# Deformable convolution and mixture of experts on one core: ten patch places instead of eight, one buffer shared by three users, expert blocks spread over the groups

## The chip, the cores and the metric

One core of a Trainium2 chip. The metric is the device time of one execution in microseconds (us), as the median of several runs. All data are float32.

## The reference, cut to what matters

The input x has 4 images of 256 channels and 64x64 pixels. One layer is computed:

```
x = x + deform_conv(layernorm_over_channels(x))      # 3x3, 256 -> 256 channels
t = tokens(x)                                        # 16384 tokens of 256
t = t + moe(layernorm(t))                            # moe(u) = u + sum over 8 experts, top 2 of a router
x = image(t)
```

The deformable convolution first runs a small 3x3 convolution (27 outputs per pixel: 18 offsets, 9 masks). For each pixel and each of the 9 taps it then samples the normalised image at a shifted, fractional position, by a weighted sum of four neighbours, and multiplies the 9 samples with the weights. In the mixture of experts each token goes to its 2 best of 8 experts (256 -> 256, GELU, 256 -> 256), and the two results are weighted and summed.

## The kernel before, in words

The tokens are cut into 32 groups of 512 (8 rows of an image; 8 groups are one image). A group is 4 tiles of 128 tokens. The kernel is an unrolled software pipeline. Iteration i (called group i in this document) does at once:

- stage A on group i: x is brought from HBM, turned by TensorE so that tokens lie on partitions (line 1128), copied by ScalarE (632), normalised (830), turned back (1139), and written to a table in HBM (441);
- stage P on group i-2: offset convolution (1153), positions and weights of the samples;
- stage B on group i-8: 36 samples (4 tiles x 9 taps), worked through in 18 pairs, the steps j = 0 to 17. GpSimd issues one indirect DMA a sample (601), which gathers 128 patches of 4 KB into one place of the ring `patch`; ScalarE scales the first corner (691), three pairs ahead; VectorE adds the other three corners (914); TensorE transposes (1196), ScalarE copies (698), TensorE multiplies with the weights (1220). The group's x is fetched a second time into `xb` and added by TensorE (1214);
- stage M on group i-9: token norm, the router's turned rows `zT` (TensorE 1291, ScalarE 769, at steps 8 and 9), logits (1298, step 10), top 2, ranks (1310, 1313), and the Tanh of line 748 at step 16, which runs once in each group from 9 to 40 and so marks them in the trace;
- stage R on group i-10: 8 indirect DMAs scatter its tokens to the region of their expert in HBM (554). The groups are collected into ten chunks of 3, 4, 4, 4, 4, 4, 3, 2, 2, 2. Where a chunk ends, the block list is made and 4 more indirect DMAs fill the ends of the regions (561).

Stage A runs in groups 0 to 31, stage B in groups 8 to 39. Groups 0 to 7 have only A and P and are written as a prologue. From group 40 on only expert work is left.

The experts' work is cut into blocks of 128 tokens: 8 x n + 7 for a chunk of n groups, 326 in all. A block is fetched (489), transposed (1231), multiplied (1240, 1263) with ScalarE's copies and GELU between (717, 726, 733), summed on VectorE (948) and stored (495). `plan()` gives each block the step in which it begins (`BEGINS`): from the step in which its chunk is complete, two of every three steps before group 40, and one of three from there on. It then gives each group the iteration of its join (`JOINS`): 8 indirect DMAs collect the experts' rows (575), VectorE mixes them (1070, 1073), and in the iteration after (`W`) TensorE turns them (1332, 1335), ScalarE copies them to `outT` (788), and SP writes them out (512).

Each engine runs its own program in order, step by step; semaphores connect them. SP issues all direct DMAs in the order of its program: in step 0 x of group i, in step 7 the output, in step 10 the table rows, in step 16 `xb`, and block fetches and stores between. The ring `patch` has `GRING` = 8 places; GpSimd waits before a gather until VectorE has summed the sample that had the place (`s_samp`, line 600). `xa`, `zT` and `outT` are three buffers of 512 KB. In the prologue x lands in five buffers in turn (`xa`, `xb`, `outT` and the halves of `ygot`).

Of the kernel before, what the change touches and what calls it, by code (L numbers as in the profile page):

```python
# [11 lines left out]
PT = 128  # L12
C = 256
CC = C // PT
# [12 lines left out]
GRING = 8  # L27
# [10 lines left out]
AHEAD = 5  # L38
# [5 lines left out]
TOP = 2  # L44
# [43 lines left out]
def plan():  # L88


    begins, joins, step = [], [], -1
    last_b = FIRST[-1] + LAG_B
    for c, n in enumerate(CHUNKS):
        ready = (FIRST[c] + n - 1 + LAG_R + 1) * PAIRS
        for _ in range(BLOCKS[c]):
            step = max(step + 1, ready)
            while step % 3 == 2 if step // PAIRS < last_b else step % 3:
                step += 1
            begins.append(step)
        done = (step + (9 if step // PAIRS < last_b else 0) + PAIRS - 1) // PAIRS  # L100
        for _ in range(n):
            joins.append(max(done, joins[-1] + 1 if joins else 0))
    return begins, joins
# [15 lines left out]
def build(nc, groups, xg, conv_w, conv_b, off_w, off_b, router_w, w1, b1, w2, b2,  # L119
# [8 lines left out]
    with ctx:  # L128
        def sb(name, shape, dt=F32):
            return ctx.enter_context(nc.sbuf_tensor(name, shape, dt))  # L130
# [4 lines left out]
        def sem(name):  # L135
            return ctx.enter_context(nc.semaphore(name))
# [21 lines left out]
        def constant(name):  # L158
# [6 lines left out]
        xa = sb("xa", [PT, CC, GT])  # L165
# [32 lines left out]
        zT = sb("zT", [PT, CC, GT])  # L198
# [48 lines left out]
        outT = sb("outT", [PT, CC, GT])  # L247


        x_ahead = [xa[:], xb[:], outT[:]] + [  # L250
            ygot[:, k].rearrange("p t c -> p (t c)").rearrange("p (k n) -> p k n", k=CC) for k in range(TOP)]

        def place_of(a):
            return a % AHEAD if a < LAG_B else 0

        def xa_of(a):
            return x_ahead[place_of(a)]

        def uses_of(a):

            return sum(place_of(k) == place_of(a) for k in range(a + 1))
# [26 lines left out]
        s_xa = [sem(f"s_xa{i}") for i in range(AHEAD)]  # L288
# [139 lines left out]
        def _(sp):  # L428
            def bring_in(a):
                if a >= AHEAD:  # L430
                    sp.wait_ge(s_a_tok, 2 * (a - AHEAD + 1) if a < LAG_B else 2 * a)
                sp.dma_start(xa_of(a), xg[a]).then_inc(s_xa[place_of(a)], 16)
# [11 lines left out]
            def prepare():  # L444
# [27 lines left out]
                sp.wait_ge(s_a_tok, 2 * LAG_B)  # L472
                sp.dma_start(xb[:], xg[0]).then_inc(s_xb, 16)
                keep_table(LAG_B - 1)
# [3 lines left out]
            def body(i, on):  # L478
# [18 lines left out]
                for j in range(PAIRS):  # L497
                    if j == 0 and on["A"]:
                        bring_in(a)
# [9 lines left out]
                    if j == 7 and on["W"]:  # L509
                        o = JOINS.index(i - 1)  # L510
                        sp.wait_ge(s_o, CC * o + CC)
                        sp.dma_start(out[o], outT[:]).then_inc(s_out, 16)
# [107 lines left out]
        def _(act):  # L620
# [58 lines left out]
            def body(i, on):  # L679
# [60 lines left out]
                for j in range(PAIRS):  # L740
# [24 lines left out]
                    if j in (8, 9) and on["M"]:  # L765
                        cc = j - 8
                        act.wait_ge(s_zt_t, CC * m + cc + 1)
                        act.wait_ge(s_logit, count(m))
                        nc.scalar.copy(zT[:, cc], ps_n[:]).then_inc(s_zt, 1)
# [14 lines left out]
                    if j in (3, 5) and on["W"]:  # L784
                        o, cc = JOINS.index(i - 1), (j - 3) // 2
                        act.wait_ge(s_out, 16 * o)
                        act.wait_ge(s_o_t, CC * o + cc + 1)
                        nc.scalar.copy(outT[:, cc], ps_n[:]).then_inc(s_o, 1)
# [326 lines left out]
        def _(pe):  # L1115
# [3 lines left out]
            def turn_channels(a, q):  # L1119
                pe.wait_ge(s_xa[place_of(a)], 16 * uses_of(a))  # L1120
# [61 lines left out]
            def body(i, on):  # L1182
# [85 lines left out]
                for j in range(PAIRS):  # L1268
# [57 lines left out]
                    if j in (3, 5) and on["W"]:  # L1326
                        o, cc = JOINS.index(i - 1), (j - 3) // 2
# [74 lines left out]
```

## Time and profile before

| what | us |
|---|---|
| median of 3 runs | 2953.13 (2950.73 to 2955.36) |
| profiled execution, its time | 2944.54 |
| profiled execution, its span | 2942.7 |
| TensorE busy (matmuls) | 2543.9 |
| VectorE busy | 2139.5 |
| GpSimd busy | 1913.2 |
| ScalarE busy | 1484.7 |

The page of the profile comes from one execution. Its parts used here are the busy time of each engine, the strips of 40 slices, the idle time before groups of instructions with what ended it, and the DMA issues. Beside it the trace was asked for waits, windows and single instructions in order of time. PE is TensorE, PEld its weight loads, DVE VectorE, ACT ScalarE, POOL GpSimd, SP the engine that issues direct DMAs (its rows read SPq). An "issue" is a wait for nothing that the profile shows.

### The profile page before, as it was taken

What the parts mean: (1) busy time and instruction counts of PE and PEld (TensorE: products, weight loads), DVE (VectorE), ACT (ScalarE), POOL (GpSimd) and SP (SyncE); (2) the same over time, 40 slices, a digit from 0 to 9 for tenths busy, and PEclk for the clock granted to TensorE, in tenths of its full rate; (3) what the DMA queues carried; (4) which work ended last, traced back from release to release, by engine and by line L of the source; (5) the groups of instructions that cost most, each with busy time, mean ns of one, the idle gap of its engine ahead of it and who ended that gap; (6) DMA issues with size and microseconds to landing.
All of it is one profiled execution on the core that took longest, in us unless ns stands there. A gap on an engine that the chain in (4) does not pass through costs nothing.

```text
span 2942.7 us, 52851 instructions
## 1 busy us (share of the span) xinstructions
PE 2543.9 (86%) x14164; PEld 2060.5 (70%) x14164; DVE 2139.5 (73%) x6795; ACT 1484.7 (50%) x3547; POOL 1913.2 (65%) x1842
## 2 busy tenths in 40 slices
PE   5788878998799987999899998999889989999796
PEld 3466666776577775777677776777767777778564
DVE  4788886778777786787877778777877877777332
ACT  3454445554355544555455554555445555555453
POOL 2567776558766557666766667666777777775642
PEclk8899999999899999999999999999999999999897
DMA  5998988888988888999898889888899899997553
GB/s 166 347 342 325 332 283 303 293 300 276 327 312 306 292 281 302 318 321 314 298 314 313 305 312 332 312 306 304 293 316 317 311 338 322 339 326 242 175 183 103
DMA packets 344283, 868.08 MB, mean 295 GB/s; under 512 B 45869, under 2 KB 162741, under 8 KB 343865
## 3 DMA queue, kind: packets, MB, share of 16 engines
q0 software_dynamic: 193664, 684.44, 65.9%
q1 hardware_dynamic: 150328, 180.28, 18.6%
q8 instruction: 121, 1.98, 0.3%
q14 instruction: 170, 1.38, 0.1%
HBM read 723.90 MB, written 140.65 MB: 294 GB/s over the span
## 4 chain that ended last, share of the span: by engine, by line
PE 57%; DVE 13%; issue 9%; DMA 8%; POOL 7%; ACT 5%; ACTq 1%; SPq 0%; DVEq 0%; POOLq 0%
PE ps_conv L1220 19%; PE ps_y L1263 9%; PE ps_f L1240 9%; DVE samp L914 7%; DMA patch<-patch_table,idx_ring 7%; PE ps_m L1153 5%; POOL patch L601 5%; PE ps_t L1196 4%; PE ps_f L1231 2%; PE ps_n L1335 2%; ACT samp L691 2%; PE ps_n L1298 1%; POOL z_rows L554 1%; ACT hT L733 1%; DVE yout L948 1%
## 5 line engine op out<-in xcount | busy, mean ns | idle before, releaser
L914 DVE SCALAR_TENSOR_TENSOR samp<-patch,w_ring,samp 128x256 f32<-128x256 f32 x3456 | 1504.2, 478 | 415.4 <-ACT samp L691 411.8
L601 POOL DMA_INDIRECT patch<-patch_table,idx_ring x1152 | 1213.9, 1054 | 673.5 <-DVE samp L914 413.2
L1220 PE MATMUL ps_conv<-convw,sampT 128*128 128x256 f32 x4608 | 1139.7, 389 | 101.7 <-ACT sampT L698 101.4
L1220 PEld LDWEIGHTS ps_conv<-convw,sampT 128*128 128x128 f32 x4608 | 849.3, 195 | 211.6 <-ACT sampT L698 118.0
L691 ACT ACTIVATE samp<-patch,w_ring 128x256 f32<-128x256 f32 x1152 | 542.8, 512 | 335.9 <-DMA patch<-patch_table,idx_ring 317.1
L698 ACT COPY sampT<-ps_t 128x512 f32<-128x512 f32 x576 | 337.2, 585 | 336.6 <-PE ps_t L1196 334.2
L1263 PE MATMUL ps_y<-w2s,hT 128*128 x1304 | 347.2, 389 | 86.5 <-DVE yout L948 85.1
L1196 PE MATMUL ps_t<-ident,samp 128*128 128x128 f32 x2304 | 360.2, 280 | 39.1 <-DVE samp L914 39.0
L575 POOL DMA_INDIRECT ygot<-y_rows,yslot x256 | 278.4, 1088 | 155.5 <-DMA y_rows<-yout 79.6
L733 ACT ACTIVATE hT<-ps_f,b1s 128x128 f32<-128x128 f32 x596 | 186.8, 363 | 379.7 <-PE ps_f L1240 379.3
L1240 PE MATMUL ps_f<-zinT,w1e 128*128 128x128 f32 x2384 | 328.8, 281 | 52.0 <-ACT zinT L726 50.6
L1240 PEld LDWEIGHTS ps_f<-zinT,w1e 128*128 128x128 f32 x2384 | 301.1, 193 | 96.9 <-ACT zinT L726 90.5
L1196 PEld LDWEIGHTS ps_t<-ident,samp 128*128 128x128 f32 x2304 | 279.5, 145 | 116.8 <-DVE samp L914 53.9
L1263 PEld LDWEIGHTS ps_y<-w2s,hT 128*128 128x128 f32 x1304 | 237.7, 192 | 148.7 <-issue 122.0
L554 POOL DMA_INDIRECT z_rows<-z,slot x256 | 280.5, 1096 | 83.8 <-issue 76.7
L948 DVE SCALAR_TENSOR_TENSOR yout<-zin,ps_y 128x256 f32<-128x256 f32 x326 | 153.5, 471 | 103.0 <-PE ps_y L1263 102.9
L717 ACT COPY w1e<-w1s 128x512 f32 x326 | 205.2, 629 | 14.4 <-issue 14.0
L1153 PE MATMUL ps_m<-chan,offw 128*96 128x512 f32 x384 | 176.5, 599 | 0.0
L1231 PE MATMUL ps_f<-ident,zin 128*128 128x128 f32 x596 | 119.4, 283 | 37.0 <-ACT hT L733 34.8
L726 ACT COPY zinT<-ps_f 128x256 f32<-128x256 f32 x298 | 109.5, 367 | 15.8 <-PE ps_f L1231 14.9
L1231 PEld LDWEIGHTS ps_f<-ident,zin 128*128 128x128 f32 x596 | 70.1, 143 | 67.3 <-issue 64.9
L1153 PEld LDWEIGHTS ps_m<-chan,offw 128*96 128x96 f32 x384 | 62.6, 167 | 75.1 <-issue 72.6
(158 smaller groups left out, 1982.7 us busy)
## 6 DMA issues: line engine op xcount, KB each, us to landing
zin<-z_rows SPq DMA_DIRECT2D x326, 136.0 KB
y_rows<-yout SPq DMA_DIRECT2D x326, 128.0 KB
patch_table<-xt SPq DMA_DIRECT2D x96, 256.0 KB
patch<-patch_table,idx_ring POOLq DMA_INDIRECT x1152, 6.4
xb<-xg SPq DMA_DIRECT2D x34, 512.0 KB, 7.0
out<-outT SPq DMA_DIRECT2D x32, 512.0 KB
xa<-xg SPq DMA_DIRECT2D x26, 512.0 KB, 9.8
patch_table<-acc SPq DMA_DIRECT2D x16, 256.0 KB
```

The lines of the kernel that those rows point to most:

```text
L554: nc.gpsimd.indirect_dma_start(z_rows, bass.IndirectOffsetOnAxis(slot[:, r, choice, t:t + 1], 0), z[:, r % 2, t], None).then_inc(s_scat[r ...
L575: nc.gpsimd.indirect_dma_start(ygot[:, choice, t], None, y_rows[c], bass.IndirectOffsetOnAxis(yslot[:, o, choice, t:t + 1], 0)).then_inc(s ...
L601: nc.gpsimd.indirect_dma_start(patch[:, n % GRING], None, table, bass.IndirectOffsetOnAxis(idx_ring[:, g % RING, s:s + 1], 0)).then_inc(s_ ...
L691: nc.scalar.activation(samp[:, n % SRING], patch[:, n % GRING, 0:C], ACT.Copy, scale=w_ring[:, gg % RING, 0, s:s + 1]).then_inc(s_first, 1)
L698: nc.scalar.copy(sampT[:, j % TRING], ps_t[j % 2][:]).then_inc(s_sampT, 1)
L914: ins = nc.vector.scalar_tensor_tensor(samp[:, n % SRING], src, w_ring[:, g % RING, c, s:s + 1], samp[:, n % SRING], ALU.mult, ALU.add)
L1153: ins = nc.tensor.matmul(ps_m[0:96], offw[:, cc, ky].rearrange("p x o -> p (x o)"), src, start=(n == 0), stop=(n == 5))
L1196: ins = nc.tensor.transpose(ps_t[j % 2][:, h, cc], samp[:, (2 * j + h) % SRING, cc * PT:(cc + 1) * PT], ident[:])
L1220: ins = nc.tensor.matmul(dst, sampT[:, j % TRING, h, cc], convw[:, k, cc], start=False, stop=(k == TAPS - 1 and cc == CC - 1), skip_group_ ...
L1231: ins = nc.tensor.transpose(block_bank(b)[:, 0, cc], zin[:, b % ZRING, cc * PT:(cc + 1) * PT], ident[:])
L1240: ins = nc.tensor.matmul(block_bank(b)[:, 1, fc], w1e[:, b % WRING, cc, fc * PT:(fc + 1) * PT], zinT[:, b % WRING, cc], start=(cc == 0), s ...
L1263: ins = nc.tensor.matmul(ps_y[:], hT[:, b % HRING, fc], w2s[:, bass.ds(e, 1), fc].rearrange("p o c -> p (o c)"), start=(fc == 0), stop=(fc ...
```

## The change

- The ring of patches has ten places instead of eight.
- `xa`, `outT` and `zT` are one buffer, `shared`. In one group x of stage A is read from it in steps 0 and 1, the output passes through it from step 3, the router's turned rows are in it from step 8 to 10, and the next x is fetched into it from step 13 of the group before its use. For this ScalarE waits before its copy to `zT` until the last output DMA has landed, before its copy to `outT` until x has been turned and the logits are computed, and SP waits before fetching x until the logits are computed. The second half of the output is made in step 4 instead of 5, and the output DMA is issued in step 5 instead of 7.
- x of groups 0 to 7 lands in places 0 to 7 of the ring of patches, without a wait. x of group 8 and the first `xb` are fetched before the table rows of group 7, not after the expert weights.
- `plan()` spreads the blocks of a chunk evenly over the steps until the next chunk is complete, at least 1.5 steps apart. By this rule groups 13 to 16 get 8, 8, 8 and 7 blocks (before 12, 12, 7 and 0), groups 17 to 32 get 10, 10, 10 and 9 in each four (before 12, 12, 12 and 3). Groups 33 to 39 keep 12 each, and the steps of all blocks from group 33 on stay as they were. The joins are in groups 18, 19, 20 and 22 to 50; before they were in 16, 17, 18, 21 to 47, 49 and 50.

```diff
-GRING = 8
+GRING = 10
-AHEAD = 5
 def plan():
-    begins, joins, step = [], [], -1
+    begins, joins, step, at = [], [], -1, 0.0
     last_b = FIRST[-1] + LAG_B
+    ready = [(FIRST[c + 1] + LAG_R) * PAIRS for c in range(len(CHUNKS))] + [0]
     for c, n in enumerate(CHUNKS):
-        ready = (FIRST[c] + n - 1 + LAG_R + 1) * PAIRS
+        at = max(at, ready[c])
+        gap = max(1.5, (ready[c + 1] - at) / BLOCKS[c])
         for _ in range(BLOCKS[c]):
-            step = max(step + 1, ready)
-            while step % 3 == 2 if step // PAIRS < last_b else step % 3:
+            step = max(step + 1, int(at))
+            while step // PAIRS >= last_b and step % 3:
                 step += 1
+            at = max(at, step) + gap
             begins.append(step)
...
-        xa = sb("xa", [PT, CC, GT])
+        shared = sb("shared", [PT, CC, GT])
+        xa = outT = zT = shared
...
         def xa_of(a):
-            return x_ahead[place_of(a)]
+            return patch[:, a].rearrange("p (k n) -> p k n", k=CC) if a < LAG_B else xa[:]
...
             def bring_in(a):
-                if a >= AHEAD:
-                    sp.wait_ge(s_a_tok, 2 * (a - AHEAD + 1) if a < LAG_B else 2 * a)
-                sp.dma_start(xa_of(a), xg[a]).then_inc(s_xa[place_of(a)], 16)
+                if a > LAG_B:
+                    sp.wait_ge(s_a_tok, 2 * a)
+                    sp.wait_ge(s_logit, count(a - LAG_M))
+                sp.dma_start(xa_of(a), xg[a]).then_inc(s_xa[min(a, LAG_B)], 16)
...
-                sp.wait_ge(s_a_tok, 2 * LAG_B)
                 sp.dma_start(xb[:], xg[0]).then_inc(s_xb, 16)
+                bring_in(LAG_B)
                 keep_table(LAG_B - 1)
...
-                    if j == 0 and on["A"]:
-                        bring_in(a)
+                    if j == 13 and on["A"] and a + 1 < groups:
+                        bring_in(a + 1)
...
-                    if j == 7 and on["W"]:
+                    if j == 5 and on["W"]:
...
                         act.wait_ge(s_logit, count(m))
+                        act.wait_ge(s_out, 16 * sum(at < i for at in JOINS))
                         nc.scalar.copy(zT[:, cc], ps_n[:]).then_inc(s_zt, 1)
...
-                    if j in (3, 5) and on["W"]:
-                        o, cc = JOINS.index(i - 1), (j - 3) // 2
+                    if j in (3, 4) and on["W"]:
+                        o, cc = JOINS.index(i - 1), j - 3
                         act.wait_ge(s_out, 16 * o)
+                        act.wait_ge(s_a_tok, 2 * min(i + 1, groups))
+                        act.wait_ge(s_logit, ranked_by(i - 1))
                         act.wait_ge(s_o_t, CC * o + cc + 1)
...
-                    if j in (3, 5) and on["W"]:
-                        o, cc = JOINS.index(i - 1), (j - 3) // 2
+                    if j in (3, 4) and on["W"]:
+                        o, cc = JOINS.index(i - 1), j - 3
                         pe.wait_ge(s_ct, o + 1)
```

## Rows read from the trace of the kernel before

**Rows 1.** Page: busy us (share) of each engine; TensorE, its clock, DMA in tenths.
```profile
PE 2543.9 (86%) x14164; PEld 2060.5 (70%) x14164; DVE 2139.5 (73%) x6795; ACT 1484.7 (50%) x3547; POOL 1913.2 (65%) x1842
...
PE   5788878998799987999899998999889989999796
...
PEclk8899999999899999999999999999999999999897
```

**Rows 2.** ScalarE in order of time: Tanh marks of groups 12 and 16.
```profile
447.15 0.19 ACT L748 ACTIVATE th<-red 128x4 f32<-128x4 f32 x1
...
786.70 0.19 ACT L748 ACTIVATE th<-red 128x4 f32<-128x4 f32 x1
```

**Rows 3.** Windows: A:B us, length, busy us (instructions) by engine, granted clock, DMA share, GB/s.
```profile
230.90:300.60 69.70, 56.95 (x284) 46.55 (x284) 57.31 (x186) 31.73 (x69) 55.10 (x48) 0.93 0.88 314
...
368.70:447.10 78.40, 57.36 (x286) 45.09 (x284) 62.14 (x214) 31.95 (x68) 58.96 (x54) 0.91 0.82 288
447.10:786.70 339.60, 288.20 (x1570) 235.43 (x1570) 251.00 (x809) 166.05 (x395) 221.72 (x207) 0.94 0.85 295
531.00:615.90 84.90, 77.25 (x454) 64.29 (x453) 62.28 (x199) 46.30 (x116) 49.88 (x49) 1.00 0.87 299
699.50:786.70 87.20, 62.98 (x284) 48.62 (x284) 66.11 (x219) 31.88 (x69) 69.13 (x64) 0.86 0.83 287
786.70:1129.60 342.90, 304.15 (x1730) 249.03 (x1730) 257.42 (x825) 178.62 (x433) 216.31 (x212) 0.98 0.87 302
869.50:956.10 86.60, 80.63 (x470) 66.24 (x469) 65.79 (x207) 47.95 (x120) 54.68 (x54) 1.00 0.90 315
1041.70:1129.60 87.90, 67.23 (x366) 54.66 (x364) 64.82 (x219) 36.40 (x83) 57.70 (x55) 0.97 0.82 279
1129.60:1469.50 339.90, 305.43 (x1730) 250.27 (x1730) 263.82 (x841) 179.54 (x433) 231.71 (x226) 0.98 0.89 310
1469.50:1814.50 345.00, 308.94 (x1746) 251.36 (x1746) 263.98 (x841) 181.35 (x437) 236.73 (x231) 0.99 0.90 313
1814.50:2153.50 339.00, 304.58 (x1730) 247.80 (x1730) 260.78 (x829) 177.76 (x432) 230.12 (x226) 0.99 0.89 309
2153.50:2708.00 554.50, 508.87 (x3029) 433.57 (x3030) 429.31 (x1294) 306.00 (x755) 401.91 (x379) 0.99 0.91 320
```

**Rows 4.** Waits in 870 to 956 us: who <- whom: us in total, times, longest.
```profile
POOL patch L601 <- DVE samp L914: 21.5, 15, 4.0
```

**Rows 5.** Waits in 700 to 787 us.
```profile
ACT samp L691 <- DMA patch<-patch_table,idx_ring: 51.8, 29, 7.4
```

**Rows 6.** TensorE in order of time: first use of `xb` in groups 8 and 9.
```profile
111.93 0.65 PE L1214 MATMUL ps_conv<-ident,xb 128*128 128x128 f32 x2
...
173.39 0.41 PE L1214 MATMUL ps_conv<-ident,xb 128*128 128x128 f32 x2
```

**Rows 7.** SP in order of time, prologue: first `xb`.
```profile
81.66 0.34 SPq L473 DMA_DIRECT2D xb<-xg  x1
```

**Rows 8.** SP and ScalarE in order of time, group 18: output issued, `zT` copied.
```profile
912.53 0.34 SPq L512 DMA_DIRECT2D out<-outT  x1
...
924.00 0.59 ACT L769 COPY zT<-ps_n 128x512 f32<-128x512 f32 x1 [1.85 <-PE ps_n L1291]
```

**Rows 9.** Page, DMA issues: KB each, median us to landing.
```profile
xb<-xg SPq DMA_DIRECT2D x34, 512.0 KB, 7.0
...
xa<-xg SPq DMA_DIRECT2D x26, 512.0 KB, 9.8
```

**Rows 10.** Chain that ended last: start us, us, what, near the end.
```profile
2906.78 14.51 issue
```

**Rows 11.** GpSimd and VectorE in order of time, group 16.
```profile
720.03 7.17 POOL L548 TENSOR_TENSOR rs_b<-ve_b,minus_half 128x4 f32<-128x4 f32 x1
...
719.88 6.41 DVE L914 SCALAR_TENSOR_TENSOR samp<-patch,w_ring,samp 128x256 f32<-128x256 f32 x16
```

More of the change, by code:

```diff
@@ L196, in build @@
         dev = sb("dev", [PT, TILES])
-        zT = sb("zT", [PT, CC, GT])
         lg = sb("lg", [PT, TILES, E])
@@ L246, in build @@
         ygot = sb("ygot", [PT, TOP, TILES, C])
[L247 to L254, printed above, removed]
         def xa_of(a):
-            return x_ahead[place_of(a)]
-        def uses_of(a):
-            return sum(place_of(k) == place_of(a) for k in range(a + 1))
+            return patch[:, a].rearrange("p (k n) -> p k n", k=CC) if a < LAG_B else xa[:]
         def xt_of(a):
@@ L287, in build @@
         s_pad = sem("s_pad")
-        s_xa = [sem(f"s_xa{i}") for i in range(AHEAD)]
+        s_xa = [sem(f"s_xa{i}") for i in range(LAG_B + 1)]
         s_xb = sem("s_xb")
@@ L1119, in turn_channels @@
             def turn_channels(a, q):
-                pe.wait_ge(s_xa[place_of(a)], 16 * uses_of(a))
+                pe.wait_ge(s_xa[min(a, LAG_B)], 16 * (max(a - LAG_B, 0) + 1))
                 if a >= LAG_B:
```

## The prediction

> **What bounds the kernel now.** I read the page's busy times first: TensorE has matmuls in 86% of the span, no other engine over 73% [rows 1]. The strip shows where the other 14% lie: at the two ends and in single dips, and the granted clock dips with them [rows 1]. So I cut the span by groups. The Tanh of step 16 runs once a group, and from its marks [rows 2] come the windows [rows 3]. The reader is to see three kinds of group in them.
>
> A group with 12 blocks and a join takes 86.6 us, of which TensorE is busy 80.6 at full clock; without a join it is 84.9 [rows 3]. GpSimd waits there 21.5 us for VectorE to free places of the ring [rows 4], so gathers are early, and TensorE with its short handshakes sets the pace.
>
> A group with few or no blocks hardly takes less. Group 16 has none and needs 87.2 us for 63.0 us of TensorE, at a clock of 0.86; group 20 begins three and its window is 87.9 us with 67.2 us of TensorE [rows 3]. In group 16 ScalarE waits 51.8 us for gathers to land [rows 5]: the path of the patches sets the pace there. Group 12, without blocks or join, takes 78.4 us, and group 10 takes 69.7 [rows 3].
>
> Each four groups thus have three bound by TensorE and one bound by gathers. They take 342.9, 339.9, 345.0 and 339.0 us for groups 17 to 32, mean 341.7, with TensorE busy 304 to 309; groups 13 to 16 take 339.6 with 288.2 [rows 3]. The matmuls taken from the full groups could lie in the fourth, where TensorE idles.
>
> **The change, part by part.**
>
> *Spread blocks, groups 17 to 32.* I need the price p of one block in a group that TensorE bounds. Group 8, with neither blocks nor join, takes 173.39 - 111.93 = 61.5 us [rows 6]; 12 blocks make it 84.9 [rows 3], so p = 23.4 / 12 = 1.95 us. From below, group 10 as the block-free one (69.7 us, but bound by gathers): 15.2 / 12 = 1.27. From above, as if the block-free group needed only TensorE's busy 56.95 us: 27.95 / 12 = 2.33. I take 1.95, since group 8 is closest to a free-running group. The difference of busy times alone, 77.25 - 56.95 over 12, is 1.69 and lies inside.
>
> Three groups go from 12 to 10 blocks and one from 3 to 9. With joins they take 3 x (86.6 - 2p) + (86.6 - 3p). I add 2 us where the chunk ends, for its four extra indirect DMAs on GpSimd, of which part should show. That is 348.4 - 9p = 330.9 us, 10.8 less than 341.7. Four times: -43 us (ends: p = 1.27 gives -19, p = 2.33 gives -57).
>
> *Spread blocks, groups 13 to 16.* Blocks go from 12, 12, 7, 0 to 8, 8, 8, 7, and the first join leaves group 16. By the group without join: 3 x (84.9 - 4p) + (84.9 - 5p) = 339.6 - 17p. To it come 5 us, an estimate, for the wait at the first block of the first chunk, which stays (block list and fetch are as before), and 4 for the fills of group 16, together 348.6 - 17p = 315.4 us. Against 339.6 that is -24 us (ends -13 and -31).
>
> *Ring of ten.* In full groups GpSimd waits for places [rows 4], but the gathers are early anyway: 0. It acts where ScalarE waits for gathers. After the spread, those are groups 10, 11 and 12. Over the 61.5 us of group 8, group 10 and 12 have 8 and 17 us extra [rows 3, 6]; group 11 has the fewer, some 7. A ring 25% deeper hides part of a gather's time, but scatters and fills also cost GpSimd issue time, which no ring takes away. Ends: 0, and about 20 (most of what isn't issue time). I take -10. In groups 13 to 16 it is what lets the formula above hold.
>
> *Prologue.* x of groups 3 to 7 is issued in the same place of SP's program as before; the removed waits were not what it waited for: 0. Now x of group 8 is issued between `xb` at 81.66 us [rows 7] and the table rows of group 7, on which the first gather depends. It adds one issue, about 0.3 us as that of `xb` [rows 7], and 512 KB of traffic ahead of them, at 314 GB/s [rows 3] 1.7 us if it is all in the way. +1 us (0 to 2).
>
> *Shared buffer.* Each wait is taken against its window in group 18. The output DMA was issued at 912.53, the copy to `zT` was at 924.00 [rows 8]. Issued one step earlier (a step is 86.6 / 18 = 4.8 us), it has 11.5 + 4.8 = 16.3 us to land. A load of the same size takes 9.8 us in the median, `xb` 7.0 [rows 9]. So the wait of ScalarE should be over. Were it not, then ScalarE's next pair of copies, TensorE's transposes and all of VectorE's sums stand behind it. The outcome can't be below 0; I take 0. The wait before `outT` is for matmuls two steps earlier, and SP's wait in step 13 for logits of step 10: 0. x is fetched five steps (24 us) before its use. The output moved by one step puts the same matmuls into step 4 rather than 5: 0, within 1 us a group either way, which the ends below leave out as it has no sign.
>
> *Groups 33 to 39* keep their blocks, and TensorE is busy 508.9 of 554.5 us [rows 3]: 0.
>
> *Tail.* One more join lies after group 40, in group 48, and one fewer before. Its matmuls fall ahead of a gap of 14.5 us in which the chain waits for the last rows [rows 10]. +2 us (0 to 5).
>
> Sum: -43 - 24 - 10 + 1 + 2 = -74 us on the profiled execution's 2944.5 us, so 2870. The median of the runs is 8.6 us above that execution (2953.1), and I carry this over: 2879 us. The ends: -19 - 13 + 0 + 2 + 5 = -25, which is 2928; -57 - 31 - 20 = -108, which is 2845.
>
> **The rivals.**
>
> *A. TensorE's idle closes too.* For it: two blocks less a group loosen the handshakes, and the clock no longer dips. Against: groups 33 to 39 have the full clock and still 8% idle [rows 3]. If TensorE is busy 96% in groups 13 to 32, they take (288.2 + 1223.1) / 0.96 = 1574 us instead of 1706.4, -132; with -7 from the other terms 2814 us.
>
> *B. Gathers set the pace of the evened groups.* For it: the four groups end with a chunk whose fills, scatters and collects all go through GpSimd, which in group 16 is busy 69.1 of 87.2 us [rows 3] before the gap ahead of each issue. Against: GpSimd's 216 to 237 us in each 343 [rows 3] leave room if evenly used. Then groups 17 to 32 stay at 341.7 a four, 13 to 16 give 12 and the ring 5: -17 + 3 = -14, 2939 us.
>
> *C. GpSimd is held up behind longer runs of VectorE.* In group 16 a power of 4 columns on GpSimd took 7.17 us, from 720.03, while VectorE summed samples 16 times in a row for 6.41 us from 719.88 [rows 11]. With ten places VectorE can run 30 such sums (five pairs) without a new gather instead of 24: 30 x 0.40 = 12 us. If one such hold-up of 7 more us comes in each of half of the 20 groups 13 to 32 and is not covered, that is +70, and the gain is gone: 2950 us. Against: the same rows give GpSimd 21.5 us of slack a full group [rows 4].
> The Trainium skill states the cause, in SBUF — State Buffer, section "SBUF: two separate sides": VectorE and GpSimd share one port pair under an exclusive lock, a VectorE instruction with two SBUF inputs contends with a GpSimd instruction that reads SBUF, and the one that comes second blocks for the whole of the other. The trace agrees as far as the 7.17 us beside 6.41 us of sums go; by that rule a deeper ring only adds to such blocking.
>
> *D. Slower: the output DMA is late at the shared buffer.* One place: ScalarE's new wait in step 8. It costs nothing up to 16.3 us of landing time and each us beyond in all 21 groups that have both an output and a `zT` (19 to 21, 23 to 40). For it: stores share the queue with table rows and the block traffic, and no row gives the landing of a store under load. It decides the sign from 16.3 + 74 / 21 = 19.8 us. At 21 us it is +4.7 x 21 = 99: 2978 us. Against: the loads' 9.8 us [rows 9].
>
> **How the numbers follow.** Chances: forecast 0.59, A 0.10, B 0.16, C 0.06, D 0.09. The likeliest gives 2879 with its own range of 2845 to 2928. To hold 8 in 10 the range takes in B (2939) at the top and the half way to A at the bottom, 2838 to 2940; outside lie most of A, C and D, a good 2 in 10. A difference of 0.2% (6 us) is about what can be told from none. Faster by more: forecast, A and B, 0.85. Within: C, 0.06. Slower: D, 0.09.
>
> **What would show it.** Right: the windows of four groups between Tanh marks near 331 us with TensorE's busy unchanged (305), those of groups 13 to 16 near 315, seven groups 33 to 39 at 554, group 12 a few us below 78. ScalarE's wait for patches gone from group 16 and halved overall. Wrong: a wait of ScalarE's copy to `zT` for the output DMA (D), single GpSimd instructions of 10 us and more beside VectorE runs (C), ScalarE still waiting for patches in the evened groups (B), or four groups at 320 (A). A step in the chunk-end group that shows no fills' share would make my 2 us there wrong.

## The result and the profile after

The changed kernel takes 2771.1 us (median; 2762.61 to 2777.97), the kernel before 2952.9: a ratio of 0.938 (interval 0.936 to 0.941), 182 us less. I had forecast 74 us less. The sign was right, the size was not, and the time lies outside my range, which ended at 2838.

The page of the kernel after comes first: busy time, TensorE's and DMA's strips, two of its costliest groups (busy us, mean ns | idle before them), and three of its DMA issues (KB each, us to landing).

```profile
span 2776.1 us, 52938 instructions
PE 2497.0 (90%) x14164; PEld 2048.4 (74%) x14164; DVE 2132.3 (77%) x6795; ACT 1483.5 (53%) x3547; POOL 1946.6 (70%) x1842
PE   5688878999899999999999999999899999998896
...
PEclk8899999999999999999999999999999999999996
DMA  5989888999999998999999999999999999984653
...
L910 DVE SCALAR_TENSOR_TENSOR samp<-patch,w_ring,samp 128x256 f32<-128x256 f32 x3456 | 1498.4, 476 | 303.6 <-ACT samp L684 300.9
L594 POOL DMA_INDIRECT patch<-patch_table,idx_ring x1152 | 1253.5, 1088 | 466.3 <-issue 267.7
...
L684 ACT ACTIVATE samp<-patch,w_ring 128x256 f32<-128x256 f32 x1152 | 538.1, 512 | 193.0 <-DMA patch<-patch_table,idx_ring 187.7
...
xb<-xg SPq DMA_DIRECT2D x32, 512.0 KB, 6.8
out<-shared SPq DMA_DIRECT2D x32, 512.0 KB, 5.1
shared<-xg SPq DMA_DIRECT2D x24, 512.0 KB, 6.7
```

The dips of [rows 1] are gone: from the eighth slice on TensorE and its clock stand at nine tenths almost to the end, with a single eight here and there, and so does DMA up to its last five slices. TensorE's busy time also fell, by 47 us from 2543.9, with the same matmuls. The busy time holds short waits between matmuls, so it is not a measure of work alone. That matters below.

The windows after are cut at the Tanh of step 16, as [rows 3] are. The columns are length, busy us (instructions) of TensorE, its weight loads, VectorE, ScalarE, GpSimd, then granted clock, DMA share and GB/s. The first line is groups 13 to 16, the second groups 17 to 20, the third group 19 alone, then groups 21 to 24, 25 to 28, 29 to 32 and 33 to 39. The last is group 15, with 8 blocks and no join.

```profile
438.20:729.10 290.90, 267.30 (x1550) 225.77 (x1551) 245.34 (x799) 166.34 (x395) 211.97 (x196) 0.99 0.94 336
729.10:1037.90 308.80, 294.99 (x1706) 247.65 (x1705) 259.33 (x833) 176.53 (x428) 236.47 (x223) 0.98 0.95 341
881.90:958.10 76.20, 75.23 (x442) 62.42 (x441) 64.89 (x206) 45.45 (x112) 60.00 (x58) 1.00 0.96 347
...
1037.90:1349.40 311.50, 296.24 (x1734) 246.65 (x1732) 261.24 (x835) 179.07 (x435) 230.78 (x221) 1.00 0.93 337
1349.40:1661.90 312.50, 302.00 (x1746) 250.99 (x1746) 262.65 (x841) 180.27 (x438) 237.00 (x228) 0.99 0.94 341
1661.90:1975.10 313.20, 298.20 (x1730) 247.86 (x1730) 260.17 (x829) 177.78 (x432) 237.45 (x228) 0.99 0.94 335
1975.10:2529.30 554.20, 512.79 (x3056) 438.60 (x3057) 428.47 (x1296) 305.93 (x758) 398.72 (x379) 0.99 0.90 321
583.60:654.80 71.20, 67.41 (x400) 57.63 (x401) 59.80 (x194) 41.90 (x101) 53.22 (x49) 1.00 0.96 346
```

| stretch | before | forecast | after |
|---|---|---|---|
| start to the Tanh of group 9 | 230.9 | +1 | 229.2, -2 |
| groups 10 to 12 | 216.3 | -10 | 209.0, -7 |
| groups 13 to 16 | 339.6 | -24 | 290.9, -49 |
| groups 17 to 32 | 1366.8 | -43 | 1246.0, -121 |
| groups 33 to 39 | 554.5 | 0 | 554.2, 0 |
| group 40 | 33.0 | - | 33.2, 0 |
| last Tanh to the end | 201.7 | +2 | 213.7, +12 |

So the missing gain sits in two stretches, both of evened groups. Group 19, with 10 blocks and a join, takes 76.2 us, where I had 86.6 - 2 x 1.95 = 82.7. Between Tanh marks, group 20 (958.1 to 1037.9), in which a chunk ends, takes 79.8. In groups 17 to 32 the mean of the twelve other groups, called full below, is 77.5 us (85.4 before), that of the four in which a chunk ends 79.1 (85.5 before).

### The profile page after: what moved, and what is told of

Same layout as the page of the kernel before. It is cut to its first block, busy times and chain, and to the rows that moved or that the text cites. A ratio compares the mean times of both kernels' runs of the same rounds, so it can differ in the third digit from the quotient of the medians.

```text
span 2776.1 us, 52938 instructions
## 1 busy us (share of the span) xinstructions
PE 2497.0 (90%) x14164; PEld 2048.4 (74%) x14164; DVE 2132.3 (77%) x6795; ACT 1483.5 (53%) x3547; POOL 1946.6 (70%) x1842
## 4 chain that ended last, share of the span: by engine, by line
PE 61%; DVE 11%; DMA 8%; issue 7%; POOL 7%; ACT 4%; SPq 1%; ACTq 0%; DVEq 0%; POOLq 0%
PE ps_conv L1216 22%; PE ps_f L1236 8%; PE ps_y L1259 8%; DVE samp L910 6%; DMA patch<-patch_table,idx_ring 6%; PE ps_t L1192 6%; PE ps_m L1149 5%; POOL patch L594 4%; PE ps_n L1331 2%; PE ps_f L1227 2%; ACT samp L684 2%; PE ps_n L1294 1%; POOL z_rows L547 1%; DMA zin<-z_rows 1%; PE ps_n L1328 1%
## 5 line engine op out<-in xcount | busy, mean ns | idle before, releaser
L594 POOL DMA_INDIRECT patch<-patch_table,idx_ring x1152 | 1253.5, 1088 | 466.3 <-issue 267.7
L1216 PE MATMUL ps_conv<-convw,sampT 128*128 128x256 f32 x4608 | 1119.3, 384 | 27.3 <-ACT sampT L691 27.2
L1216 PEld LDWEIGHTS ps_conv<-convw,sampT 128*128 128x128 f32 x4608 | 838.8, 193 | 124.3 <-ACT sampT L691 32.9
L684 ACT ACTIVATE samp<-patch,w_ring 128x256 f32<-128x256 f32 x1152 | 538.1, 512 | 193.0 <-DMA patch<-patch_table,idx_ring 187.7
L1236 PE MATMUL ps_f<-zinT,w1e 128*128 128x128 f32 x2384 | 334.4, 284 | 70.1 <-ACT zinT L719 68.4
L568 POOL DMA_INDIRECT ygot<-y_rows,yslot x256 | 269.2, 1052 | 155.4 <-issue 69.2
L1149 PEld LDWEIGHTS ps_m<-chan,offw 128*96 128x96 f32 x384 | 61.9, 165 | 75.2 <-issue 71.9
```

Of the source, the lines that this page charges most:

```text
L568: nc.gpsimd.indirect_dma_start(ygot[:, choice, t], None, y_rows[c], bass.IndirectOffsetOnAxis(yslot[:, o, choice, t:t + 1], 0)).then_inc(s ...
L594: nc.gpsimd.indirect_dma_start(patch[:, n % GRING], None, table, bass.IndirectOffsetOnAxis(idx_ring[:, g % RING, s:s + 1], 0)).then_inc(s_ ...
L684: nc.scalar.activation(samp[:, n % SRING], patch[:, n % GRING, 0:C], ACT.Copy, scale=w_ring[:, gg % RING, 0, s:s + 1]).then_inc(s_first, 1)
L1149: ins = nc.tensor.matmul(ps_m[0:96], offw[:, cc, ky].rearrange("p x o -> p (x o)"), src, start=(n == 0), stop=(n == 5))
L1216: ins = nc.tensor.matmul(dst, sampT[:, j % TRING, h, cc], convw[:, k, cc], start=False, stop=(k == TAPS - 1 and cc == CC - 1), skip_group_ ...
L1236: ins = nc.tensor.matmul(block_bank(b)[:, 1, fc], w1e[:, b % WRING, cc, fc * PT:(fc + 1) * PT], zinT[:, b % WRING, cc], start=(cc == 0), s ...
```

## Experiments

The first theory, S in the texts on record, was that the spacing of the blocks loosens the handshakes of a group. Its rival G was that the gathers' ring does it. The medians stand beside the kernel before, 2952 to 2955 us in every set, with the interval of the ratio.

**Ring of eight places.**

```diff
-GRING = 10
+GRING = 8
```

> The changed kernel with a ring of eight places again. Theory S (even spacing of the blocks made the gain; a block that follows its neighbour by one step costs more than one that follows by two): eight places lose only where gathers set the pace, 10 to 40 us, 2780 to 2810 us, and a group of 10 blocks stays within 2 us of 76. Theory G (ten places let every group run denser): most of what the forecast missed goes, 2850 us or more, groups of 10 blocks at 80 us or more.

Measured: 2837.2 us, ratio 0.962 (0.959 to 0.964), 66 us above the changed kernel. The window is a group of 10 blocks and a join, the waits (who <- whom: us in total, times, longest) are of the same stretch.

```profile
829.10:907.30 78.20, 73.19 (x436) 62.07 (x435) 64.82 (x205) 44.10 (x108) 56.92 (x57) 1.00 0.94 333
...
POOL patch L594 <- DVE samp L910: 7.9, 9, 2.9
```

GpSimd waits 7.9 us in this group for places, but the group takes 78.2 us, still 4.5 under my 82.7. The chunk-end groups lose more (82.5 us in the mean against 79.1) than the full ones (79.3 against 77.5). Over the run ScalarE waits 257.6 us for gathers to land; it is 187.7 after and 317.1 before. The total lies between what the two theories expected, and neither holds alone: a part of the gain needs no ring, and a part needs it.

**Old plan with the new ring.** Only the function `plan()` is put back.

```diff
...
-        at = max(at, ready[c])
-        gap = max(1.5, (ready[c + 1] - at) / BLOCKS[c])
+        ready = (FIRST[c] + n - 1 + LAG_R + 1) * PAIRS
...
-            step = max(step + 1, int(at))
-            while step // PAIRS >= last_b and step % 3:
+            step = max(step + 1, ready)
+            while step % 3 == 2 if step // PAIRS < last_b else step % 3:
...
-            at = max(at, step) + gap
```

> The changed kernel with the old plan of the blocks (12, 12, 12, 3 in four groups), so ten places and the shared buffer alone. Theory S: groups of 12 blocks keep their 86.5 us, only groups of few blocks get faster by 5 to 15 us each, together 2880 to 2920 us. Theory G: groups of 12 blocks fall to 82 us or less, total under 2870 us.

Measured: 2931.3 us, ratio 0.993 (0.991 to 0.995). On the dense plan ring and shared buffer together are worth 22 us; what each brings there wasn't measured. Groups of 12 blocks and a join still take 86.6 to 87.7 us.

**New plan alone**, on the kernel before: eight places, separate buffers, x and output where they were.

```diff
...
-        ready = (FIRST[c] + n - 1 + LAG_R + 1) * PAIRS
+        at = max(at, ready[c])
+        gap = max(1.5, (ready[c + 1] - at) / BLOCKS[c])
...
-            step = max(step + 1, ready)
-            while step % 3 == 2 if step // PAIRS < last_b else step % 3:
+            step = max(step + 1, int(at))
+            while step // PAIRS >= last_b and step % 3:
...
+            at = max(at, step) + gap
```

> The kernel before with only the new plan of the blocks: eight places, separate buffers, output in steps 3 and 5. If the shared buffer and the moved output are neutral, it equals the run of the changed kernel with eight places within 10 us. If they gain, it is slower than that by more. Theory S says 2780 to 2810 us, theory G 2850 us or more.

Measured: 2856.7 us, ratio 0.969 (0.966 to 0.973). The plan alone brings 96 us, more than my sum for all parts. The way from before to after is now in three steps: plan -96, shared buffer with its earlier x and output -20 (to the ring-of-eight run), two more places -66. Ring and buffer without the plan bring 22, the whole change 182: the parts help each other by 64 us. The profiled executions show where each step of this way falls, in us:

| stretch | before | plan alone | and shared buffer | and ten places | forecast |
|---|---|---|---|---|---|
| groups 13 to 16 | 339.6 | 313.5 | 306.6 | 290.9 | 315.4 |
| groups 17 to 32 | 1366.8 | 1298.5 | 1281.2 | 1246.0 | 1324 |
| mean full group | 85.4 | 80.0 | 79.3 | 77.5 | - |
| mean chunk-end group | 85.5 | 84.6 | 82.5 | 79.1 | - |

TensorE's waits in groups 17 to 32 show why the ring counts on the new plan. The two lines are for the kernel before, the plan alone and the changed kernel, in this order; `yout` is VectorE's sum of a block, `zinT` ScalarE's copy of a block's transposed rows.

```profile
PE ps_y L1263 <- DVE yout L948: 42.6, 42, 2.4
PE ps_f L1240 <- ACT zinT L726: 26.2, 17, 3.0
...
PE ps_f L1243 <- ACT zinT L729: 68.3, 36, 4.7
PE ps_y L1266 <- DVE yout L951: 12.0, 14, 2.1
...
PE ps_f L1236 <- ACT zinT L719: 29.1, 21, 2.8
PE ps_y L1259 <- DVE yout L944: 15.2, 15, 2.3
```

The plan takes 31 of 43 us from the wait for `yout`, but the wait for `zinT` grows by 42. As I read it, ScalarE, which runs its program in order, is then held by patches that haven't landed. Eight places with the shared buffer have 57.6 us of this wait, ten places 29.1.

**Same load, other spacing.** Each chunk's blocks stay in nearly the same groups, but up to the fifth chunk every second one begins a step after its neighbour.

```diff
+        if c < 5:
+            for b in range(len(begins) - BLOCKS[c] + 1, len(begins), 2):
+                begins[b] = begins[b - 1] + 1
```

> The changed kernel with as many blocks in each group as it has, but before group 33 every second block begins one step after its neighbour and the gap follows. Theory S: the neighbours cost 1 us and more a pair, groups of 10 blocks at 80 to 83 us, total 2840 to 2900 us. Theory N (only the number of blocks in a group counts, each block of the last few being dearer): no change within 10 us of 2771.

Measured: 2830.5 us, ratio 0.959 (0.957 to 0.962): 59 us lost with the same number of blocks, all ten places and x early. This is group 19 in this kernel, with 442 matmuls as in the changed kernel's group 19, and what TensorE waits for in it:

```profile
893.10:978.60 85.50, 77.92 (x442) 64.07 (x441) 65.55 (x207) 45.54 (x111) 59.21 (x58) 0.98 0.91 314
...
PE ps_y L1262 <- DVE yout L947: 4.9, 4, 2.3
PE ps_f L1239 <- ACT zinT L722: 1.5, 1, 1.5
PE ps_f L1230 <- ACT hT L729: 0.9, 2, 0.5
```

It takes 85.5 us against 76.2, and the waits named are those of the dense groups before. All groups just ahead of a chunk's end take 85.5 to 88.8. The others differ less, as between the marks some of them begin 9 blocks and some 11; groups 17 to 32 together take 1294.4 us against 1246.0. So spacing is a cause of its own: what a group costs depends not only on how many blocks it holds.

**Which handshake.** These are TensorE's waits in a group of 12 blocks and a join before (group 18, the 86.6 us of [rows 3]), and under them the whole run's waits at the matmul of the blocks' results.

```profile
PE ps_y L1263 <- DVE yout L948: 2.7, 3, 1.4
PE ps_f L1240 <- ACT zinT L726: 1.5, 1, 1.5
PE ps_f L1231 <- ACT hT L733: 1.4, 3, 0.5
...
  DVE yout L948: 85.1, 73
```

The same views of the kernel after, group 19:

```profile
PE ps_f L1227 <- ACT hT L726: 0.5, 1, 0.5
PE ps_y L1259 <- issue: 0.3, 1, 0.3
...
  DVE yout L944: 47.5, 35
```

`ps_y` is one bank. TensorE must not begin the result of block b before VectorE has summed block b-1 (`pe.wait_ge(s_yout, b)`). TensorE multiplies in its step +1 after the begin, VectorE sums in its step +4 (VectorE runs some pairs ahead). With two blocks in every three steps the sum is late for the next block. With 1.8 steps between blocks it is not. To test that alone I took the old plan's kernel, dense as before, and summed one step earlier:

```diff
-FETCH, BEGUN, HIDDEN, RESULT, SUMMED, STORED = (-2, -5), (0, 0), (0, 4), (1, 8), (4, 9), (5, 10)
+FETCH, BEGUN, HIDDEN, RESULT, SUMMED, STORED = (-2, -5), (0, 0), (0, 4), (1, 8), (3, 9), (5, 10)
```

> The run with the old plan (ten places, shared buffer, 2931 us) with VectorE's sum of a block three steps after its begin instead of four, so that the result bank is free earlier. If the wait for that bank is part of what a dense group loses: groups of 12 blocks fall from 87.5 us by 2 to 3, total 2880 to 2905 us. If the waits only move to another handshake: 2925 to 2940 us, and TensorE's idle stays near 6 us a group under another name.

Measured: 2833.0 us, ratio 0.959 (0.957 to 0.961), against 2931.3 for the same kernel without the edit. One digit is worth 98 us, about what the new plan alone brings. First the old-plan kernel: group window, TensorE's waits in it, and the whole run's wait at the result matmul.

```profile
951.00:1037.60 86.60, 80.39 (x470) 66.13 (x469) 62.34 (x199) 47.81 (x119) 49.81 (x49) 1.00 0.88 306
...
PE ps_y L1256 <- DVE yout L941: 3.1, 4, 1.4
...
  DVE yout L941: 97.4, 85
```

The same with the sum a step earlier:

```profile
921.60:1004.10 82.50, 79.38 (x470) 66.50 (x469) 62.42 (x199) 48.00 (x120) 49.20 (x48) 1.00 0.89 312
...
PE ps_f L1233 <- ACT zinT L716: 1.5, 1, 1.5
PE ps_f L1224 <- ACT hT L723: 1.4, 3, 0.5
...
  DVE yout L941: 14.4, 4
```

The wait for `yout` goes from 97.4 us in 85 times to 14.4 in 4, which is 83 us of the 98, and the same group with the same blocks and join goes from 86.6 to 82.5. Group 14, without a join, goes from 84.9 to 79.5, group 34 from 78.3 to 75.3. I had expected 2880 to 2905 us and got more: the wait was a larger part of a dense group than I gave it.

**Nine places.** The ring's size is 9.

> The changed kernel with nine places. If the gain of the ring in the evened groups grows with each place (eight: 2837 us, ten: 2771): near 2804 us. If ten is past the knee and groups of 10 blocks are at TensorE's floor already with nine: 2775 to 2790 us. If the gain needs ten (an even number of pairs and a gather issued five pairs ahead): 2825 us or more.

Measured: 2787.3 us, ratio 0.944 (0.941 to 0.947). The doses are 2837, 2787 and 2771 us for 8, 9 and 10 places: -50, then -16. ScalarE's wait for landings goes 257.6, 198.7, 187.7 with them, and GpSimd's wait for places 273.8, 201.0, 163.6.

**Output where it was.** The two steps of the output and its DMA are put back.

```diff
-                    if j == 5 and on["W"]:
+                    if j == 7 and on["W"]:
...
-                    if j in (3, 4) and on["W"]:
-                        o, cc = JOINS.index(i - 1), j - 3
+                    if j in (3, 5) and on["W"]:
+                        o, cc = JOINS.index(i - 1), (j - 3) // 2
```

> The changed kernel with the output again in steps 3 and 5 and its DMA issued in step 7, shared buffer and ten places kept. If the moved output made the 20 us between the run of the plan alone and the run with eight places and shared buffer: 2785 to 2795 us. If the earlier fetch of x made it: within 5 us of 2771. A possible loss: the output DMA then has one step less to land before the copy to zT (rival D of the prediction), which would show as a wait of ScalarE in step 8.

Measured: 2777.5 us, ratio 0.941 (0.938 to 0.944); the runs reach from 2771.4 to 2783.5 and overlap the changed kernel's. By the medians the move is worth 6 us, which these runs can't tell from none. The copy to `zT` waited for the output's DMA once, for 3.6 us.

**x fetched in its own group**, as before.

```diff
-                    if j == 13 and on["A"] and a + 1 < groups:
-                        bring_in(a + 1)
+                    if j == 0 and on["A"] and a > LAG_B:
+                        bring_in(a)
```

> The changed kernel with x of each group from 9 on fetched in step 0 of its own group, as before, and not in step 13 of the group ahead. If the earlier fetch made the 20 us: 2785 to 2800 us, with TensorE waiting for x in steps 0 and 1. If the moved output made it: within 5 us of 2771.

Measured: 2794.8 us, ratio 0.947 (0.944 to 0.949): fetching x early brings 24 us, about what plan-alone and ring-of-eight differ by. How it does so I had wrong: TensorE shows no wait for x in steps 0 and 1. The loss is spread over the windows, 8 us in groups 13 to 16 and 8 or 9 in groups 17 to 32, and TensorE's wait for `zinT` is 80.1 us over the run against 68.4. x now takes 9.5 us to land against 6.7. Which transfer x collides with, I didn't settle.

**Lighter groups 33 to 39.** The least gap between begins is 1.8 steps instead of 1.5. That leaves 10 or 11 blocks in these groups and puts 13 more behind the last.

```diff
-        gap = max(1.5, (ready[c + 1] - at) / BLOCKS[c])
+        gap = max(1.8, (ready[c + 1] - at) / BLOCKS[c])
```

> The changed kernel with blocks at least 1.8 steps apart instead of 1.5: groups 33 to 39 get 10 or 11 blocks instead of 12, and 13 blocks more lie after group 40. Theory S: groups 34 to 39 fall from 78.4 us to 71 or less (two blocks of 1.96 us and some 3 us of stalls), 50 us gained, and the tail grows by 13 blocks of 3 us, 39 us; total 2750 to 2765 us. If spacing costs nothing, the groups fall by 3.9 us only (27 us) and the tail outweighs it: 2775 to 2790 us.

Measured: 2796.4 us, ratio 0.946 (0.944 to 0.949), a loss of 25. Groups 34, 36 and 38 fall from 78.3 to between 72.4 and 74.4, 2 to 3 us a block; the theory had said 71 or less. But 35, 37 and 39, where chunks end, rise from between 77.7 and 79.0 to between 79.1 and 82.8, and the stretch behind the last Tanh grows by 31 us. Over the seven groups TensorE's wait for `yout` falls from 16.7 to 1.6 us, while its wait for `zinT` rises from 15.4 to 43.5 and ScalarE's for gathers from 1.3 to 55.5: once more the gathers come next. A block moved to the tail costs over 2 us there, so the total went the other way from what I expected.

**What binds the evened groups now.** Three kernels ask this. The first moves fewer bytes: `xb` fetches 64 of its 512 columns, and from group 16 on table rows are written for 16 of 64 columns.

```diff
+                        w = HW if a < 16 else 16
...
-                                     xn_of(a)[HW * r:HW * r + HW]).then_inc(s_tab[a % 2], 16)
+                                     xn_of(a)[HW * r:HW * r + w]).then_inc(s_tab[a % 2], 16)
...
-                        sp.dma_start(xb[:], xg[x]).then_inc(s_xb, 16)
+                        sp.dma_start(xb[:, :, 0:64], xg[x][:, :, 0:64]).then_inc(s_xb, 16)
```

> The changed kernel with less DMA traffic: of each xb fetch in the loop only 1/8 of the columns, and of the table rows of groups 16 to 31 only a quarter, some 0.45 MB a group from 8 on and up to 1.2 MB in groups 16 to 31, of about 26 MB. Part of the computation is left out by this. If the DMA engines' rate sets the evened groups' time (they move 336 to 347 GB/s, share 0.95): 2.5 to 3.5 us less in each of groups 17 to 31, 40 to 55 us together, 2715 to 2735 us. If TensorE sets it: within 10 us of 2771.

Measured: 2757.8 us, ratio 0.934 (0.931 to 0.937), 13 us less. Full groups take 76.9 us in the mean instead of 77.5; more of the gain is in chunk-end groups (77.0 instead of 79.1). The transfer rate binds full groups little or not at all.

The second leaves out half of the convolution's matmuls in seven of nine taps.

```diff
-                        for cc in range(CC):
+                        for cc in range(CC if k in (0, TAPS - 1) else 1):
```

> The changed kernel with half of the convolution's matmuls left out in 7 of 9 taps (only the first 128 channels are multiplied there), 3.3 us of 0.236 us each a tile, 13 us a group. Part of the computation is left out by this. If TensorE alone sets the evened groups' time: 76 falls to 64 us, total 2400 to 2500 us. If the next bound (GpSimd's issue, some 70 us a group, or the DMA rate) lies close behind: groups of 10 blocks at 72 to 75 us, chunk-end groups unchanged at 79, total 2640 to 2720 us.

Measured: 2731.4 us, ratio 0.925 (0.922 to 0.927), 40 us less. The window is a group of this kernel.

```profile
800.60:877.00 76.40, 63.94 (x371) 53.23 (x372) 65.39 (x206) 44.52 (x108) 60.80 (x56) 0.96 0.94 343
```

TensorE is 11 us less busy than in group 19 of the changed kernel, and the group takes the same 76 us; groups 17 to 32 together are 11.5 us shorter, and the seven groups 33 to 39 are 17. So with the work evened, a second bound lies right behind TensorE: GpSimd's row of indirect DMAs. Its busy 60.8 us and 15.6 us of idle time before 52 of them fill this window. Group 24 of the changed kernel, in which a chunk ends, shows it. First its window, then GpSimd's groups in it (busy us, mean ns | idle before).

```profile
1270.10:1349.40 79.30, 73.17 (x424) 59.94 (x422) 69.61 (x230) 44.71 (x108) 62.15 (x61) 1.00 0.95 347
...
L594 POOL DMA_INDIRECT patch<-patch_table,idx_ring x37 | 37.3, 1007 | 11.2 <-issue 9.1 <-DMA y_rows<-yout 1.4 <-DVE samp L910 0.6
L547 POOL DMA_INDIRECT z_rows<-z,slot x8 | 10.0, 1250 | 2.4 <-issue 2.4
L568 POOL DMA_INDIRECT ygot<-y_rows,yslot x8 | 8.5, 1068 | 2.4 <-issue 2.1 <-DMA y_rows<-yout 0.3
L554 POOL DMA_INDIRECT z_rows<-zeros,zidx x4 | 4.5, 1121 | 1.1 <-issue 0.8 <-DVE samp L910 0.3
```

The 57 indirect DMAs take 60.3 us and 17.1 us before them, some 0.3 us each, of which 14.4 is put down to issue: 77.4 of 79.3 us. Group 19 is as full: 60.0 us busy and 16.2 us of such idle time, in 76.2. To test it, the third kernel halves the fills and doubles their size, which also moves them to other places between the gathers:

```diff
-ZDMAS = 2
+ZDMAS = 4
-FILL_AT = (20, 25, 29, 33)
+FILL_AT = (22, 31)
```

> The changed kernel with two indirect DMAs of twice the rows instead of four at each end of a chunk, the same bytes. GpSimd loses two issues of 1.3 us in each of groups 12, 16, 20, 24, 28, 32, 35, 37 and 39. If GpSimd's issue sets the pace of the groups that end a chunk (busy 62.2 us and 17 us of gaps between issues in 79.3 us of group 24): 1 to 3 us less in each up to group 32, 8 to 15 us together, 2756 to 2765 us. If it does not: within 4 us of 2771.

Measured: 2754.0 us, ratio 0.933 (0.931 to 0.935), 17 us faster than the change. The chunk-end groups fall from 79.1 us in the mean to 74.7, the full ones from 77.5 to 76.7. This window is group 24:

```profile
1259.50:1334.90 75.40, 73.62 (x433) 61.28 (x432) 69.14 (x231) 44.23 (x108) 59.50 (x57) 1.00 0.95 352
```

Two fills fewer, 3.9 us less, at the same bytes: more than the 2 x 1.4 us of their own issue, but this window also holds 35 gathers where that of the changed kernel holds 37.

**Both edits on top of the change**: two fills, and the sum a step earlier.

> The run with two fills at each chunk end (2754 us), also with the sum one step earlier. If the bank's wait matters only where blocks are dense: groups 17 to 32 unchanged, groups 33 to 39 (12 blocks) 1 to 3 us faster each, total 2735 to 2748 us. If VectorE now waits for TensorE instead: slower than 2760 us.

Measured: 2737.5 us (2731.8 to 2740.7), ratio 0.927 (0.926 to 0.928), faster than both kernels: 34 us under the changed one. Of this 17 are the earlier sum's, which is worth a sixth of what it is worth on the dense plan. It falls in groups 33 to 39, which are as dense as before: 533.6 us against 553.6 with two fills alone. In groups 13 to 32 the even plan leaves 17 us of the wait for `yout`, where the kernel before has 53.

## Why the prediction was wrong

**What bounds it** was right in kind: three groups of four bound by TensorE and its handshakes, one by gathers, and evening them brings the gain. I wrote "TensorE with its short handshakes sets the pace" and then gave those handshakes no term in the sum. Two terms failed: the ring's, by some 56 us, and that of the spread blocks, by some 29. The shared buffer's 0 missed another 20.

**Spread blocks, groups 17 to 32: forecast -43, measured -68 by the plan alone and -121 with the rest.** The step that failed here is the term 3 x (86.6 - 2p). The price p itself stands as that of a block's matmuls: in the tail they last 8 at L1240 and 4 at L1263, 0.89 and 0.87 us, and two transposes some 0.2, together 1.96. But the term has no room for waits that go with the dense spacing and not with the block. As I read the code with the rows, TensorE waits for `ps_y` when the next block comes one step later and not when it comes two later. At 1.8 steps most of this goes. That it is 4 us of a dense group is shown by the summed-earlier run (86.6 to 82.5 without any block moved). With eight places the plan brings out only a part of it: a full group goes from 85.4 to 80.0 us in the mean, where the price alone gives 81.5. The rest, down to 77.5, came with the buffer and the ring.

I also took group 8's 61.5 us [rows 6] as what TensorE needs without blocks. It wasn't free-running. This is ScalarE's wait for gathers in it, between the two lines of [rows 6].

```profile
ACT samp L691 <- DMA patch<-patch_table,idx_ring: 20.4, 21, 2.2
```

A group with 8 blocks takes 71.2 us after, and 71.2 - 8 x 1.96 is 55.5, so the free floor may lie nearer to that, an estimate.

**Groups 13 to 16: -24 forecast, -49 measured.** The plan alone brings -26 here, shared buffer and ring 7 and 16 more. So the formula 339.6 - 17p with its 9 us came out close with eight places, where I had thought it needs the ring. This may be luck, as it has the same gap for waits as the one above. The 5 us for the first block and 4 for the fills of group 16 can't be told apart in it.

**Ring of ten: -10 forecast, -66 measured** by the ring-of-eight run. This is the largest miss, and the step that failed is the 0 for full groups. I costed the ring as the kernel before would use it, in groups 10 to 12 only, and there it was of the right size (-5 from eight places to ten). In full groups I set it at 0 because TensorE was late there. The old-plan run agrees with that 0 for the old plan, as its groups of 12 blocks don't get shorter. But the plan takes TensorE's waits for `yout` away, and then the gathers are next: of the 66 us some 35 lie in groups 17 to 32 and 16 in groups 13 to 16. The edits were not additive, and I added them. I wrote of the ring in groups 13 to 16 that "it is what lets the formula above hold". I should have priced it for all evened groups.

**Shared buffer: 0 forecast, about -20 measured**, which fits x's earlier fetch (24 us with ten places). The waits that I weighed behaved as worked out. ScalarE's copy waited for the output's DMA once, 1.9 us, and the output landed in 5.1 us in the median and 7.7 at most against my window of 16.3. What I left out is a gain by the move itself. I listed it as a wait that can only cost.

**Start, +1: -2 measured**, within the size of such a term. **Groups 33 to 39, 0: 554.5 and 554.2.**

**Tail, +2: +12 in this execution.** Other kernels with the same blocks and joins in the tail end 205 to 215 us behind their last Tanh, the old-plan run 204.7, the kernel before 201.7. So the extra join's own part can't be told from this scatter.

**Rivals.** A, with 2814 us, was nearest; I gave it 0.10. Its ground, that two blocks less loosen the handshakes, was a part of the mechanism; it named no ring. What I held against it, that groups 33 to 39 have full clock and still 8% idle [rows 3], is no objection: they are as dense as before. Its size was too small because it kept TensorE's busy sum of 1511 us, which holds part of the waits: after, the five windows from group 13 to 32 sum to 1459 us of busy TensorE, for 8466 matmuls where there were 8506 [rows 3].

B did not come for the four as a whole, but in part: the chunk-end groups are bound by GpSimd's issue. My 2 us for that were too few: 79.1 us in the mean against 77.5, with one block of 1.96 less, is 3.6. D did not come. C can be read in one line, the power on GpSimd that took 7.17 us in [rows 11]; here it is after:

```profile
L541 POOL TENSOR_TENSOR rs_b<-ve_b,minus_half x32: 1045/1137/1322, 181.2 to 2539.9; 128x4 f32<-128x4 f32 x32
```

Its longest is 1.32 us in 32. One issue of a gather took 7.6 us, in group 8, where the longest before was 4.5. But in all 22 indirect DMAs hold GpSimd for over 2.5 us after, and 34 did before. The Trainium skill's rule in SBUF — State Buffer, section "SBUF: two separate sides", that one of VectorE and GpSimd blocks for the whole of the other's instruction at their shared port pair, would have let a deeper ring add to such hold-ups. By the trace after, long instructions on GpSimd come singly and not more often than before.

## What to carry to other kernels

An interval between two handshakes that is just too short costs its wait at every repetition, and the engine still shows as 93% busy. Before pricing "so much work less", compare the spacing of the work with the latency of each single buffer behind it. A second edit that is worth little now can be worth a third of the whole gain after the first: price it against the kernel that the first edit leaves.

## What the runs showed of the hardware

The busy time of TensorE in a window holds part of its short waits. It fell from 80.6 us with 12 blocks [rows 3] to 75.2 with 10, 2.7 us a block, where the matmuls of a block last 1.96.

Indirect DMAs are priced by their number. In the groups shown they take GpSimd 1.0 to 1.25 us each in the mean and a gap of 0.3 us, gathers of 512 KB as well as fills. Fills of double size take no longer than the others (median 0.99 against 1.01 us). Some 58 to 61 of GpSimd's instructions fill a group of 76 to 79 us. Two fills of double size in place of four made the chunk-end groups 4.4 us shorter in the mean.

The DMA share is 0.93 to 0.96 in the evened groups, at 335 to 347 GB/s, and 352 in the two-fills kernel. The Trainium skill puts the limit of HBM for one core near 358 GB/s (DMA: Bandwidth & Descriptors, section "Specifications"). The rows of these windows stay just under it, and the run with fewer bytes shows that most groups aren't waiting for it.

TensorE's granted clock is 0.98 to 1.00 over each four evened groups. Before, group 16 had 0.86, with TensorE busy for 63.0 of 87.2 us, but each four from group 17 on had 0.98 or 0.99 as well [rows 3]. So the clock fell where TensorE idled most, in group 16, and it explains little of the gain in groups 17 to 32.
